# Gate and up products of chunks 1 to 3 as seven block products for eight, with partial sums read from PSUM

**Profiler page.** One profiled execution on the slowest core, in us unless ns is written; L12 is line 12 of the kernel. 1 busy time (PEld: TensorE's weight loads), 2 busy tenths in 40 slices (PEclk: granted clock), 3 DMA queues, 4 the chain that ended last, 5 costly groups with the idle time before them and its releaser, 6 DMA issues.

```text
span 710.3 us, 12393 instructions
## 1 busy us (share of the span) xinstructions
PE 657.8 (93%) x4042; PEld 332.6 (47%) x4042; DVE 353.9 (50%) x748; ACT 304.4 (43%) x480; POOL 319.9 (45%) x436
## 2 busy tenths in 40 slices
PE   7676989998999999899998999999999999999995
PEld 6564445555544444443444444444444444444442
DVE  4774767775677888766354562322132221322222
ACT  3443566666565655565244351243203332043311
POOL 5663767776764555564163433233312332133321
PEclk9997999999999999999999999999999999999998
DMA  9434343233233223352023100100001000000001
GB/s 216 105 96 113 93 118 108 78 104 91 76 80 104 91 76 88 109 179 60 16 70 94 30 0 16 45 0 0 0 16 45 0 0 0 30 30 0 0 15 44
DMA packets 55628, 43.20 MB, mean 61 GB/s; under 512 B 31201, under 2 KB 45601, under 8 KB 55585
## 3 DMA queue, kind: packets, MB, share of 16 engines
q1 hardware_dynamic: 51072, 36.19, 18.4%
q0 software_dynamic: 3232, 6.29, 3.1%
q10 hardware_dynamic: 1280, 0.16, 0.2%
HBM read 26.77 MB, written 12.71 MB: 56 GB/s over the span
## 4 chain that ended last, share of the span: by engine, by line
PE 81%; DVE 9%; ACT 3%; issue 3%; DMA 2%; POOL 1%; SPq 0%; ACTq 0%; DVEq 0%; POOLq 0%
PE PS L1301 31%; PE PS L1327 16%; PE PS L1268 10%; PE PS L1280 7%; PE PS L1140 4%; PE PS L1223 3%; DVE rowmax L934 3%; PE PS L1241 2%; PE PS L1292 1%; PE PS L1225 1%; DVE REG_W L861 1%; PE PS L1107 1%; ACT REG_P L676 1%; PE PS L1244 1%; DMA REG_P<-in_L_attn_Wuv 1%
## 5 line engine op out<-in xcount | busy, mean ns | idle before, releaser
L1301 PE MATMUL PS<-OT,REG_W 128*128 (+1 forms) x1024 | 227.5, 381 | 0.0
L1301 PEld LDWEIGHTS PS<-OT,REG_W 128*128 (+1 forms) x1024 | 100.3, 98 | 126.2 <-issue 12.0
L676 ACT ACTIVATE REG_P<-PS,kscale 128x512 f32<-128x512 f32 x160 | 107.0, 689 | 86.7 <-PE PS L1241 52.4
L934 DVE TENSOR_REDUCE rowmax<-PS 128x1 f32<-128x512 f32 (+3 forms) x176 | 108.6, 631 | 66.7 <-PE PS L1225 66.4
L563 POOL TENSOR_TENSOR REG_P<-STK,REG_P 128x512 f32 (+1 forms) x64 | 74.0, 1157 | 129.1 <-ACT REG_P L707 129.1
L1038 DVE SCALAR_TENSOR_TENSOR STK<-PS,sup,STK 128x512 f32<-128x512 f32 x64 | 48.0, 750 | 118.8 <-PE PS L1301 111.2
L519 POOL TENSOR_SCALAR_AFFINE_SELECT REG_P<-REG_P 128x256 f32<-128x256 f32 (+1 forms) x160 | 59.7, 379 | 72.9 <-ACT REG_P L676 72.3
L707 ACT ACTIVATE REG_P<-STK 128x512 f32 (+1 forms) x64 | 40.1, 627 | 92.9 <-DVE STK L1038 92.9
L1223 PE MATMUL PS<-STK 96*128 96x512 f16 (+3 forms) x256 | 65.0, 305 | 9.1 <-DVE rowmax L934 4.4
L1280 PE MATMUL PS<-WoT,OT 128*128 128x512 f32 x128 | 64.8, 600 | 1.0 <-DVE REG_W L877 0.6
L1327 PE MATMUL PS<-STK,REG_P 128*128 128x512 f16 x256 | 57.9, 379 | 0.0
(11 more groups left out here) (154 smaller groups left out, 847.6 us busy)
## 6 DMA issues: line engine op xcount, KB each, us to landing
REG_W<-in_L_attn_x SPq DMA_DIRECT2D x32, 256.0 KB, 2.9
STK<-SX SPq DMA_DIRECT2D x48, 128.0 KB, 3.0
STK<-SK SPq DMA_DIRECT2D x48, 128.0 KB, 3.4
SX<-REG_W SPq DMA_DIRECT2D x16, 256.0 KB, 3.3
SK<-REG_W SPq DMA_DIRECT2D x16, 256.0 KB, 2.4
out_x<-WoT SPq DMA_DIRECT2D x16, 256.0 KB, 2.0
REG_W<-in_L_ffn_w_gate POOLq DMA_DIRECT2D x4, 512.0 KB, 3.4
REG_W<-in_L_ffn_w_up POOLq DMA_DIRECT2D x4, 512.0 KB, 3.5
```

Of the source, the lines that this page charges most:

```text
L676: act.activation(prob[:, n % 2, k, :], bank(2 + v % 2), ACT.Exp, scale=kscale[:, 2:3])\
L934: dve.tensor_reduce(rowmax[:, n % 2, heads[0]:heads[-1] + 1, s], PS[:, u % 2, 0:len(heads) * w].rearrange("p (i c) -> p i c", c=w), AX.X, ...
L1301: last = pe.matmul(bank(2 * m + u).rearrange("p (s t) -> p s t", t=P), w_gu[:, m, k, bass.ds(i * P, P)], x2T[:, bass.ds(c * GROUPS + k, 1) ...
```

**Timings so far.**

| | before |
|---|---|
| time, median of 3 runs | 709.21 us |
| the profiled execution's own time | 712.07 us |
| its span in the trace | 710.3 us |
| TensorE matmul busy | 657.8 us, 93% |
| VectorE, ScalarE, GpSimd busy | 50%, 43%, 45% |
| TensorE's share of the chain that ended last | 81% (L1301, the gate and up products, 31%; L1327, the down products, 16%) |
| granted TensorE clock, mean | 0.979 |
| stretch 453 to 508 us (gate and up of chunk 1): TensorE, VectorE, ScalarE, GpSimd busy | 55.00, 14.10, 20.98, 18.23 us |

**Computes.**

```python
# x after the attention layer: (4, 512, 512), 2048 tokens of 512
gate = silu(einsum('bsh,ho->bso', x, w_gate) * s_gate)     # w_gate (512, 2048) int8
up   = einsum('bsh,ho->bso', x, w_up) * s_up               # w_up   (512, 2048) int8
fuse = gate * up
y    = einsum('bsh,ho->bso', fuse, w_down) * s_down        # w_down (2048, 512) int8
# layer: x + layernorm(ffn(layernorm(x)))
```

**Change tried.** In chunks 1 to 3 the inner columns are split into a left and a right half, the 512 inputs into two halves, and the 512 tokens into two halves. Of each pair of tiles (j, 8 + j) the eight block products are replaced by seven (`m1` to `m7`, Winograd's form of Strassen's scheme), each of 8 matmuls of 256 columns. Sums of the weights (f16) are made once, on GpSimd, from the end of chunk 0 on (`weight_sums`, in four quarters); sums of the activations are made for each chunk on VectorE (`operand_sums`) and split into high and low halves that take the place of the chunk before in `x2T`. The partial sums P1, U2 and U3 are built up in one PSUM bank, and ScalarE copies each to SBUF before the next product is added to the bank (`copy_p1`, `copy_u2`, `copy_u3`); VectorE adds the copies to other products. The loops over chunks and tiles are unrolled. The last normalizations of a chunk stand on ScalarE in among the first pairs of the next (`y_out`). The down products of the first 128 tokens of a chunk are interleaved with the last products. The scale of `x2` is 512 for 2048.

```diff
--- before.py
+++ after.py
@@ -35,13 +35,15 @@
 EPS = 1e-5
 QUADS = BATCH * GROUPS
 ASLOTS = 11
-X2_SCALE = 2048.0
+X2_SCALE = 512.0
 KEY_BOUND = 256.0
 LATENT_MAX = 11.5
 FUSE_BOUND = 32000.0
 RAW_BOUND = 2.0 ** 16
 NEG = -1e30
 EARLY = 3
+PAIRS = ITILES // 2
+WCOLS = CHUNK // 2
 
 
 SETUP_PE = ["mean", "vecT", "wuvT", "bdoT", "U", "G", "wukT", "bdqT", "N", "A", "fuseT",
@@ -165,12 +167,13 @@
         NM = sb("NM", [P, 2, 2, GH * SEQ_TILES], f16)
         NMT = sb("NMT", [P, 2, HD], f16)
         Rc = sb("Rc", [P, SEQ // HD], f32)
-        T1 = sb("T1", [P, SEQ], f32)
-        RA = sb("RA", [P, SEQ], f32)
+        TR = sb("TR", [P, 2, SEQ], f32)
+        T1, RA = TR[:, 0, :], TR[:, 1, :]
         GMN = sb("GMN", [P, GROUPS, 3, P], f32)
         WoT = sb("WoT", [P, GROUPS, EMB], f32)
         bo_all = sb("bo_all", [P, EMB], f32)
         sdown = sb("sdown", [P, EMB], f32)
+        w_e2 = sb("w_e2", [P, 3 * WCOLS], f32)
         REG_W = sb("REG_W", [P, 3 * GROUPS * INTER], f16)
         V = sb("V", [P, TILES, HEADS, HD], f32)
         OT = sb("OT", [P, QUADS, SEQ], f32)
@@ -238,6 +241,14 @@
         f_y = carve(STK, 1024, [2, EMB])
         w_dn = [carve(t, at, [ITILES // 2, EMB], f16) for t, at in ((REG_P, 8192), (STK, 3072))]
         f_out = WoT[:, :, :]
+
+        w_p1 = carve(STK, 0, [2, 2, WCOLS])
+        w_u2 = carve(STK, 2048, [2, 2, WCOLS])
+        w_u3 = bo_all[:, :].rearrange("p (m c) -> p m c", m=2)
+        w_e1 = TR[:, :, :]
+        x_sum = [carve(STK, at, [2, CTILES, P]) for at in (0, 2048)]
+        w_s2, w_s3 = (carve(REG_W, at, [2, 2, INTER // 2], f16) for at in (8192, 10240))
+        w_s4 = [carve(t, at, [2, INTER // 2], f16) for t, at in ((STK, 5120), (GMN, 0))]
 
 
         PS = ctx.enter_context(nc.psum_tensor("PS", [P, 8, 512], f32))
@@ -362,6 +373,34 @@
         chunk_stored = sem("chunk_stored")
         out_stored = sem("out_stored")
         PRIMED = 2
...
 
         w_gate, w_up, w_down = (w.bitcast(mybir.dt.int8) for w in (w_gate, w_up, w_down))
         x_tiles = x.rearrange("b (s p) e -> p (b s) e", p=P)
@@ -371,6 +410,17 @@
 
             at = 4 if t < PAIRED else 6
             return PS[:, at:at + 2, :].rearrange("p m (g c) -> p m g c", c=P)
+
+        def alpha(n):
+            return PS[:, n % 2, :].rearrange("p (m c) -> p m c", m=2)
+
+        def beta(n):
+            return PS[:, 2 + n % 2, :].rearrange("p (m c) -> p m c", m=2)
+
+        gamma = PS[:, 6, :].rearrange("p (m c) -> p m c", m=2)
+
+        def pair(c, j):
+            return (c - 1) * PAIRS + j
 
         def across(r):
 
@@ -595,6 +645,8 @@
                 for u in range(CTILES):
                     t = c * CTILES + u
                     st = small[:, u % 2, 64:]
+                    if c == 0 and u:
+                        weight_sums(u)
                     wait_apart(pool, y_stats, t + 1, tally)
                     pool.tensor_scalar(st[:, 8:9], st[:, 7:8], EPS, None, ALU.add).then_inc(y_pool, 1)
                     pool.wait_ge(y_pool, t * 2 + 1)
@@ -604,11 +656,42 @@
                     pool.tensor_scalar(st[:, 10:11], st[:, 6:7], st[:, 9:10], -1.0, ALU.mult, ALU.mult)\
                         .then_inc(y_rstd, 1)
 
+            def weight_sums(q):
+
+                if q == 0:
+                    pool.wait_ge(gate_done, ITILES)
+                    pool.wait_ge(up_done, ITILES)
+                    pool.wait_ge(o_x2T_done, TILES)
+                left, right = (slice(at + WCOLS * q, at + WCOLS * q + WCOLS) for at in (0, INTER // 2))
+                a11, a12 = (w_gu[:, :, k:k + 2, left] for k in (0, 2))
+                a21, a22 = (w_gu[:, :, k:k + 2, right] for k in (0, 2))
+                s2 = w_s2[:, :, :, left]
+                pool.tensor_tensor(w_s3[:, :, :, left], a11, a21, ALU.subtract).then_inc(w_weights, 1)
+                pool.wait_ge(w_weights, 5 * q + 1)
+                pool.tensor_tensor(a21, a21, a22, ALU.add).then_inc(w_weights, 1)
+                pool.wait_ge(w_weights, 5 * q + 2)
+                pool.tensor_tensor(s2, a21, a11, ALU.subtract).then_inc(w_weights, 1)
+                pool.wait_ge(w_weights, 5 * q + 3)
+                for m in range(2):
+                    pool.tensor_tensor(w_s4[m][:, :, left], a12[:, m, :, :], s2[:, m, :, :], ALU.subtract)\
+                        .then_inc(w_weights, 1)
+
+            def low2(n, j):
+                pool.wait_ge(w_hi2, n + 1)
+                pool.tensor_tensor(fused[:, 1, PAIRS + j, :], w_e2[:, 0:CHUNK], fused[:, 0, PAIRS + j, :],
+                                   ALU.subtract).then_inc(w_lo2, 1)
+
+            def low1(n, j):
+                pool.wait_ge(w_hi1, n + 1)
+                pool.tensor_tensor(fused[:, 1, j, :], w_e1[:, 0, :], fused[:, 0, j, :], ALU.subtract)\
+                    .then_inc(w_lo1, 1)
+
+            weight_sums(0)
             finish(0)
-            with pool.Fori(1, BATCH) as c:
-                with pool.Fori(0, ITILES // 2) as j:
-                    for u in range(2):
-                        fused_low(c * ITILES + (j * 2 + u), j * 2 + u, u)
+            for c in range(1, BATCH):
+                for j in range(PAIRS):
+                    low2(pair(c, j), j)
+                    low1(pair(c, j), j)
                 finish(c)
 
 
@@ -754,22 +837,88 @@
                     act.wait_ge(c_done, QUADS)
                 feeding(slot, [(1, silu), (3, fused_high)])
 
-            def finish(c):
-                for u in range(CTILES):
-                    st = small[:, u % 2, 64:]
-                    act.wait_ge(y_rstd, c * CTILES + (u + 1))
-                    act.activation(f_y[:, u % 2, :], f_y[:, u % 2, :], ACT.Identity,
-                                   scale=st[:, 9:10], bias=st[:, 10:11]).then_inc(y_ln, 1)
-
-            finish(0)
-            with act.Fori(1, BATCH) as c:
+            def y_out(c, u):
+                st = small[:, u % 2, 64:]
+                act.wait_ge(y_rstd, c * CTILES + (u + 1))
+                act.activation(f_y[:, u % 2, :], f_y[:, u % 2, :], ACT.Identity,
+                               scale=st[:, 9:10], bias=st[:, 10:11]).then_inc(y_ln, 1)
+
+            def operand_high(c):
+
+                act.wait_ge(w_op_ready, 4 * c)
+                if c == 1:
+                    act.wait_ge(up_done, ITILES)
+                else:
+                    act.wait_ge(w_m3_done, pair(c, 0))
+                for h in range(2):
+                    at = GROUPS * (c - 1) + 2 * h
+                    act.activation(x2T[:, at:at + 2, :, 0, :], x_sum[h], ACT.Copy).then_inc(w_ophi_ready, 1)
+
+            def copy_p1(n):
+                act.wait_ge(w_m1_done, n + 1)
+                wait(act, w_c11_ready, n - 1)
+                act.activation(w_p1[:, n % 2, :, :], alpha(n), ACT.Copy).then_inc(w_p1_copied, 1)
+
+            def copy_u2(n):
+                act.wait_ge(w_m6_done, n + 1)
+                wait(act, w_c12_ready, n - 1)
+                act.activation(w_u2[:, n % 2, :, :], alpha(n), ACT.Copy).then_inc(w_u2_copied, 1)
+
+            def copy_u3(n):
+                act.wait_ge(w_m7_done, n + 1)
+                wait(act, w_c22_ready, n)
+                act.activation(w_u3, alpha(n), ACT.Copy).then_inc(w_u3_copied, 1)
+
+            def silu22(n, i):
+                act.wait_ge(w_c22_ready, n + 1)
+                act.activation(w_e2[:, WCOLS:2 * WCOLS], w_e2[:, WCOLS:2 * WCOLS], ACT.Silu, scale=sgate[:, i:i + 1])\
+                    .then_inc(w_silu22, 1)
+
+            def silu21(n, i):
+                act.wait_ge(w_m4_done, n + 1)
+                wait(act, w_lo2, n)
+                act.activation(w_e2[:, 0:WCOLS], alpha(n)[:, 0, :], ACT.Silu, scale=sgate[:, i:i + 1])\
+                    .then_inc(w_silu21, 1)
+
+            def silu1(n, i):
+                act.wait_ge(w_c11_ready, n + 1)
+                act.wait_ge(w_c12_ready, n + 1)
+                act.activation(w_e1[:, 0, :], w_e1[:, 0, :], ACT.Silu, scale=sgate[:, i:i + 1]).then_inc(w_silu1, 1)
+
+            def high2(n, j):
+                act.wait_ge(w_fuse22, n + 1)
+                act.wait_ge(w_fuse21, n + 1)
+                act.activation(fused[:, 0, PAIRS + j, :], w_e2[:, 0:CHUNK], ACT.Copy).then_inc(w_hi2, 1)
+
+            def high1(n, j):
+                act.wait_ge(w_fuse1, n + 1)
+                act.activation(fused[:, 0, j, :], w_e1[:, 0, :], ACT.Copy).then_inc(w_hi1, 1)
+
+            for c in range(1, BATCH):
+                operand_high(c)
+                for u in range(CTILES - 1):
+                    y_out(c - 1, u)
                 act.wait_ge(down_done, c * CTILES + 1)
-                with act.Fori(0, ITILES // 2) as j:
-                    for u in range(2):
-                        i = j * 2 + u
-                        silu(c * ITILES + i, i, u)
-                        fused_high(c * ITILES + i, i, u)
-                finish(c)
+                for j in range(PAIRS + 1):
+                    n = pair(c, j)
+                    if j < PAIRS:
```

(221 more changed lines are left out.)

**Forecast.** It took TensorE to bound the old stretch, then a ScalarE and VectorE ring, with GpSimd's weight sums stalling chunk 1: 709.2 - 12 + 4 + 17.5 = 718.7 us. It predicted 718 us, 8 times in 10 between 703 and 729.

**After the run.** New time over old: 1.012, so slower.

The changed kernel takes 717.3 us (median of 4 runs, 716.89 to 719.10) where the kernel before takes 709.82 us (median of 4): a ratio of 1.012, 95% interval 1.0092 to 1.0148. It is slower by about 1.2%.

The account below looks back on a forecast made before the run.

Parts of the forecast that it names:

- TensorE alone would need 6.2 us a pair: Products of a tile pair in chunks 1 to 3: 56 matmuls of 256 columns at 0.11 us each, 6.2 us.
- The ring over ScalarE and VectorE: Per pair, program order from one copy of P1 to the next: 6.2 to 6.5 us, taken as 6.4; 12 us saved.
- the hand-overs: Four passes of work between ScalarE and VectorE in each pair's ring, put at some 0.15 us each.
- 1.3 us lost at the start and end of each chunk: Copies between dependent products at each chunk's start, together with its end: 1.3 us each, 4 us back in all.
- a stall of 17.5 us: First pair of chunk 1: M4 starts near 477 us, not 459.5, behind GpSimd's weight sums and statistics; about 17.5 us lost.
- the 9.3 and 1.3 us of the prediction: GpSimd after the last transposes: weight sums 9.3 us a quarter; the four row statistics of chunk 0 add 5 us.
- the 6.2 put for them: TensorE's work ahead of M4 in chunk 1's first pair: entered at 453.3 us, M4 possible near 459.5.
- The way by which the time could have ended on the other side: GpSimd adds f16 at twice the mixed rate, no stall, about 701 us; chance of over 0.5% faster 0.2.

**Why the prediction was right, and where its terms were not.**

The prediction was 718 us and slower; the kernel takes 717.3, 1.012 of the kernel before. The main cause of the outcome is the one it named: the sums of the weights on GpSimd. With them left out, and the same products made from plain weight tiles, the kernel took 692.6 us, 0.9746 of the kernel before: the sums cost about 26 us, more than the 18 us that the products save. The sign and the cause were understood; that the number came out within 1 us was luck. Two errors cancelled: 10 us too little saved, 8 to 9 us too little lost. The steps in turn:

- *TensorE alone would need 6.2 us a pair.* Measured 6.11 us: 56 matmuls of 256 columns at 0.109 us. The Trainium skill's page "TensorE: Matmul & The Clock Gate", section "Wait — 56ns, not 53.3ns?", states start to start as columns by 2.4 GHz and about 2.5 ns more in the warm state. The trace agrees: 109 ns for 256 columns, 216 for 512, so halving the columns costs a little more than it halves.
- *The ring over ScalarE and VectorE (copy, Silus, fuses, sums, high half, next copy) takes 6.2 to 6.5 us and holds a pair to 6.4.* This step was wrong. In the steady part TensorE ran without a gap at 6.11 us a pair, and the ring held 0.69 us of waiting for TensorE, so that by itself it needs about 5.4 us. The durations were nearly right (5.5 us for 5.6, the copy 0.58 us for 0.68). What did not come were the hand-overs, 0.6 us put on top: the four of them cost 0.03 to 0.10 us each, and neighbours on one engine start up to 0.1 us before the end of the one ahead. So 0.82 us a pair was saved and not 0.5, about 20 us and not 12.
- *1.3 us lost at the start and end of each chunk.* Measured about 0.5: chunk 2 takes 77.04 us, where 8 pairs at 6.11 us and 128 down matmuls at 0.216 come to 76.5. Its first pairs have no wait; one of 0.4 us before the last down matmuls of the first 128 tokens is for GpSimd's last low half. Together with the pairs the saving was 18 us and not 8.
- *GpSimd makes the last statistics of chunk 0 ready near 475 us; ScalarE's last normalization and its copy of the partial sum U3 are queued behind them, so the product M4 of the first pair starts near 477, a stall of 17.5 us.* The mechanism held: the normalization started at 479.4 us, the copy at 480.2, M4 at 480.8. A round of a quarter of the sums and one set of statistics, with VectorE out of the way, took 10.6 us, which is the 9.3 and 1.3 us of the prediction. The first round took 17 us: its sums were slower beside VectorE's (2.98 us for 2.45), it waited 3.2 us for VectorE's first statistics, and the inverse root took 1.5 us for 0.57. The copy of the partial sum P1 is queued the same way, behind the third normalization, and held the product M6 up for 8.0 us; the prediction did not have that gate, but M4's opens later and so holds the time.
- *What the prediction did not see.* First, VectorE's sums of the activations, in the same stretch, took 11.7 us where without GpSimd's sums they took 5.3. They stand ahead of the scaling of the first down tile, and that held TensorE up for 6.6 us. Second, the clock: after each of its three waits TensorE's granted clock was 0.55 to 0.69 for a stretch. Against the same matmuls at full clock that cost 2.8 us after the first wait (16 matmuls in 6.3 us for 3.45), and 1.6 and 1.4 us after the other two. So the loss was 26 us (9.6 before chunk 1 and 16.4 in it) where 17.5 had been put.

The first stall looks like 9.6 us of the loss, but is nearly free. With only VectorE's order changed, so that it scales the first down tile before it makes its sums, the stall was gone, and the kernel still took 1.008 of the time before: TensorE arrived 9.6 us earlier and waited 14.5 us at M6. Chunk 1 then lost 25.1 us by itself. That is the stall that the prediction had put at 17.5, and where it was short can be read from this run: M4 started 56.0 us after the start of the down products and not 51.8 (4.3 us; beside VectorE GpSimd's first two rounds took 13.5 and 12.3 us for 10.6), the slow clock from M4 on cost 2.4 us, and the 48 matmuls ahead of M4 need 5.2 us and not the 6.2 put for them (1.0 us).

With only GpSimd's order changed, three quarters of the sums behind the statistics, it took 0.998. With both it took 0.986. That is still 8 us above the kernel without the sums, because the moved sums then ran beside the first pairs, delayed the low halves of the fused tiles (VectorE waited up to 2.25 us for one) and stretched VectorE's half fuse from 0.5 or 0.6 to as much as 2.1 us. How these 8 us divide between the two was not measured.

The way by which the time could have ended on the other side, f16 sums at twice the rate, did not come about: 512 elements took 1.15 us, as for mixed types.

**What to carry to other kernels.**

Fewer columns on the engine that sets the pace were worth what the distance of matmul starts said (56 at 0.109 us for 32 at 0.216); what decided was one-time preparation on GpSimd (1.15 us for 512 elements of two inputs, where VectorE alone takes 0.69), put in front of short instructions for which others wait. Before such work is placed in a queue, list what stands behind it in program order on that engine, and then on every engine that waits for it. Of two waits in a row, removing the earlier one may only lengthen the later one: price them by the gate that opens last, and test the repairs together.

**What the runs showed of the hardware.**

- GpSimd and VectorE slowed each other, depending on where VectorE's inputs lay. Beside GpSimd's sums, VectorE's sum of two SBUF inputs took 1.58 us for 0.71 (four in 6.33 us, against 2.87 alone), and the residual sum, of two SBUF inputs too, up to 1.75 us for 0.66. Its scaling of a PSUM tile (0.68 us) and its statistics of one SBUF input (0.69 us) took the same in both cases. The sums of GpSimd took up to 2.98 us for 2.45 and 2.11. The Trainium skill's page "SBUF — State Buffer", section "Who interferes with whom", tells of a port pair that the two share as an exclusive lock, taken by VectorE instructions with two SBUF inputs against GpSimd instructions that read SBUF. The trace agrees in that only VectorE instructions of that kind grew longer; no run here shows the lock itself.
- TensorE's clock fell in waits of 5 to 8 us and stayed at the lower level for a while after them: granted 0.66 in the first wait, 0.55 in the 6.3 us of work after it, then 1.00. With VectorE's order alone changed, where TensorE waited 14.5 us, it was 0.50 over ten us of standing still. The short waits of 0.3 to 1.1 us, with the sums spread over the first pairs, left it at 1.00 and the matmuls at 0.109 us each.
- GpSimd's sum of two tensors took 1.15 us for 512 elements with all operands f16, 1.16 with a f32 input. The Trainium skill's page "GPSIMD Engine Reference", section 3.1, puts the cost of two inputs on reading them through one port, element by element; that no type made it faster here agrees with it.
